# Gated recurrence with a routed expert layer: block table read four entries at a time, and the token sums of the last tiles placed anew

**Trace summary.** How to read it: one execution, slowest core, us unless ns; L and a number is a source line. 1 busy time by engine, 2 the same in 40 slices (tenths; PEclk the granted TensorE clock), 3 DMA queues, 4 the chain that set the end, 5 groups by cost and what they waited for, 6 DMA issues and landing times.

```text
span 442.0 us, 9449 instructions
## 1 busy us (share of the span) xinstructions
PE 375.2 (85%) x2120; PEld 301.4 (68%) x2121; DVE 295.6 (67%) x1017; ACT 261.1 (59%) x585; POOL 228.5 (52%) x242
## 2 busy tenths in 40 slices
PE   2877786963989888998899999999799979996944
PEld 1643354653664754556799999999799969996933
DVE  3768598999988936861455555555477747674882
ACT  2679787767486125111677776777677747772710
POOL 2000000661777777777776666666476636662550
PEclk9996968795596668999999999999999989996986
DMA  7990000130324999636576666666898688878825
GB/s 249 401 350 3 0 0 1 61 119 0 120 105 166 383 430 393 231 133 217 189 222 199 193 182 201 183 199 187 250 300 293 193 273 250 277 202 270 276 52 186
DMA packets 41852, 87.72 MB, mean 198 GB/s; under 512 B 7204, under 2 KB 32295, under 8 KB 41296
## 3 DMA queue, kind: packets, MB, share of 16 engines
q1 hardware_dynamic: 28384, 54.77, 38.1%
q0 software_dynamic: 10704, 30.07, 18.5%
q10 hardware_dynamic: 2720, 2.40, 1.6%
HBM read 49.81 MB, written 39.71 MB: 203 GB/s over the span
## 4 chain that ended last, share of the span: by engine, by line
PE 60%; DVE 13%; DMA 8%; ACT 8%; issue 6%; DVEq 2%; ACTq 2%; SPq 1%; POOL 0%; POOLq 0%
PE PS L1348 19%; PE PS L1355 9%; PE PS L1236 6%; PE PS L1214 6%; DMA payload_and_xn_t<-choice_rows 5%; PE PS L1340 5%; PE PS L1168 4%; PE PS L1287 3%; PE PS L1191 2%; DMA resid<-in_x 2%; DVE st L713 2%; PE PS L1206 2%; PE PS L1204 2%; DVEq L1073 1%; ACTq L654 1%
## 5 line engine op out<-in xcount | busy, mean ns | idle before, releaser
L454 POOL DMA_INDIRECT bucket_rows<-payload_and_xn_t,dest x96 | 99.4, 1035 | 116.5 <-DVE dest L916 88.1
L1348 PE MATMUL PS<-block_rows_t,block_gate_up_weights 128*128 128x128 f32 x1016 | 137.3, 279 | 0.1
L1348 PEld LDWEIGHTS PS<-block_rows_t,block_gate_up_weights 128*128 128x128 f32 x1016 | 126.0, 195 | 1.1 <-ACT block_rows_t L661 0.7
L656 ACT ACTIVATE block_gate_up_weights<-expert_weights 128x512 f32 x127 | 80.2, 631 | 35.0 <-issue 28.5
L1355 PE MATMUL PS<-expert_weights,block_hidden_t 128*128 x254 | 78.2, 390 | 9.8 <-DVE block_hidden_t L1079 9.7
L470 POOL DMA_INDIRECT choice_rows<-block_out_s,block_meta x64 | 63.9, 999 | 43.3 <-issue 25.8
L661 ACT ACTIVATE block_rows_t<-PS 128x256 f32<-128x256 f32 x127 | 46.4, 366 | 18.7 <-PE PS L1340 18.7
L1074 DVE COPY block_meta<-block_rows_s 128x2 f32 x127 | 23.2, 182 | 47.7 <-issue 47.5
L1079 DVE TENSOR_TENSOR block_hidden_t<-block_silu_t,PS 128x128 f32<-128x128 f32 x127 | 36.3, 286 | 24.4 <-ACT block_silu_t L648 21.6
L1340 PE MATMUL PS<-ident,block_rows_s 128*128 128x128 f32 x254 | 49.3, 276 | 1.5 <-DVE resid L957 1.3
L1108 DVE TENSOR_TENSOR resid<-resid,payload_and_xn_t 128x256 f32<-128x256 f32 x90 | 38.1, 424 | 15.6 <-DMA payload_and_xn_t<-choice_rows 14.5
(11 more groups left out here) (212 smaller groups left out, 508.1 us busy)
## 6 DMA issues: line engine op xcount, KB each, us to landing
block_rows_s<-bucket_rows SPq DMA_DIRECT2D x127, 160.0 KB
payload_and_xn_t<-choice_rows SPq DMA_DIRECT2D x16, 768.0 KB, 6.0
bucket_rows<-pad_rows SPq DMA_DIRECT2D x1, 5120.0 KB, 25.7
expert_weights<-in_experts SPq DMA_DIRECT2D x1, 4224.0 KB, 13.9
expert_weights<-in_experts SPq DMA_DIRECT2D x1, 3456.0 KB, 15.8
expert_weights<-in_experts SPq DMA_DIRECT2D x1, 2688.0 KB, 18.2
resid<-in_x SPq DMA_DIRECT2D x4, 512.0 KB, 9.6
expert_weights<-in_experts SPq DMA_DIRECT2D x1, 1920.0 KB, 15.2
```

The lines of the kernel that those rows point to most:

```text
L454: nc.gpsimd.indirect_dma_start(out=bucket_ap[:, :], out_offset=bass.IndirectOffsetOnAxis(ap=dest[:, t, k:k + 1], axis=0), in_=PAY[:, t, :] ...
L656: A(ws[:, r, :], W[:, bass.ds(first, KD * 2 * P)], ACT.Copy)
L1348: ins = mm(PS[:, 2 + r, g * P:(g + 1) * P], ws[:, r, (2 * k + g) * P:(2 * k + g + 1) * P], xT[:, r, k * P:(k + 1) * P], start=(k == 0), st ...
```

**Timings so far.**

| what | us |
|---|---|
| time, median of 3 | 440.63 |
| profiled execution, its own time | 444.08 |
| its span in the profile | 442.0 |
| busy in the span: PE, DVE, ACT, POOL | 375.2, 295.6, 261.1, 228.5 |
| first block's transposes on PE | 211.44 |
| last block's gate and up on PE begin | 422.43 |
| last scatter of choices issued by POOL | 427.27 |
| last two tiles' choice loads issued from | 429.55 |
| tile 14 summed on PE from | 433.99 |
| tile 15 summed on DVE from | 436.03 |

**Computes.**

```python
x = x + recurrence(layernorm(x), W_in, b_in, W_gx, b_gx, W_ga, b_ga, a_real, a_imag, W_out, b_out)
xf = layernorm(x).reshape(-1, 256)                      # 2048 tokens
w, idx = gate(xf, gate_w)                               # 6 of 32 experts for each token
c = zeros((T, E)).at[arange(T)[:, None], idx].add(w)
g = einsum('td,eid->tei', xf, w11)                      # inner width 128
u = einsum('td,eid->tei', xf, w33)
y = einsum('tei,te,edi->td', silu(g) * u, c, w22)
x = x + y + (silu(xf @ sw1.T) * (xf @ sw3.T)) @ sw2.T
```

**Change tried.** The block table is read with one load into four registers on SyncE, ScalarE, VectorE and TensorE, at every fourth step, where each step had a load of its own; TensorE has two banks of four. VectorE makes one add in a step with adds (before, two from tile 8 on); tile 8's adds begin at step 114 (before 113), tile 9's at step 120 (before 117); tiles 10 and 11 are added behind the last block. TensorE sums tiles 12, 13 and 14 in three PSUM banks, tile 15 stays with VectorE. The choices of tiles 14 and 15 are read in three transfers of two choices each, each with a semaphore. ScalarE stores tiles 0 to 9 and 12 to 14, SyncE 10, 11 and 15. At which block a tile's choices are loaded (`LOAD_AT`) is unchanged.

```diff
--- before.py
+++ after.py
@@ -57,10 +57,13 @@
     VE = EARLY_PHASES * E
     FAR = float(1 << 22)
     RING = 6
-    PE_SUM = NT - 2
+    PE_SUMS = (12, 13, 14)
+    PE_SUM_BANKS = (4, 5, 0)
+    PIECES = 3
+    IN_PIECES = (14, 15)
     LOAD_AT = {0: 70, 1: 73, 2: 76, 3: 79, 4: 94, 5: 97, 6: 100, 7: 103, 8: 117, 9: 119, 10: 121, 11: 123}
-    ADD_AT = {0: 66, 1: 72, 2: 78, 3: 84, 4: 90, 5: 96, 6: 102, 7: 108, 8: 113, 9: 117, 10: 121, 11: 125}
-    ADD_RATE = {n: 1 if n < 8 else 2 for n in range(NT)}
+    ADD_AT = {0: 66, 1: 72, 2: 78, 3: 84, 4: 90, 5: 96, 6: 102, 7: 108, 8: 114, 9: 120}
+    QUADS = 4
 
     xt_d = x.rearrange("b (t p) d -> b p t d", p=P)
     out_d = out.rearrange("b (t p) d -> (b t) p d", p=P)
@@ -178,7 +181,6 @@
                         (2, 0): (0, 1), (2, 1): (4, 5), (3, 0): (0, 1), (3, 1): (4, 5)}
         after_loop = xs[:, :, :].rearrange("p s r -> p (s r)")
         PROD = [after_loop[:, n * SEQ:(n + 1) * SEQ] for n in range(4)]
-        SUMMED = after_loop[:, 0:D]
         scratch = [0]
 
         def table_scratch(n):
@@ -271,6 +273,7 @@
         s_y = sem("block_out")
         s_ys = [sem(f"block_scattered{i}") for i in range(NY)]
         s_cin = [sem(f"choices_loaded{i}") for i in range(NT)]
+        s_piece = {(n, q): sem(f"choice_piece{n}_{q}") for n in IN_PIECES for q in range(PIECES)}
         s_fin = sem("token_tile_summed")
         s_sump = sem("token_tile_psum")
         s_fin_act = sem("token_tile_summed_act")
@@ -376,12 +379,16 @@
 
             rows_scattered(0, EARLY_CHUNK + 1)
 
+            first_rows = [sp.alloc_register(f"first_row{q}") for q in range(QUADS)]
+
             def load_block(j, slot, taken):
 
+                if slot % QUADS == 0:
+                    sp.reg_load(first_rows, tabs[0:1, bass.ds(j, QUADS)])
                 if taken is not None:
                     sp.wait_ge(s_xtp, taken)
                     sp.wait_ge(s_meta, taken)
-                row = sp.value_load(tabs[0:1, bass.ds(j, 1)], min_val=0, max_val=E * CAP - P)
+                row = sp.snap(first_rows[slot % QUADS], min_val=0, max_val=E * CAP - P)
                 sp.dma_start(xs[:, slot, :], bucket_ap[bass.ds(row, P), :]).then_inc(s_xs[slot], 16)
 
             def load_choices(n):
@@ -390,7 +397,14 @@
                     sp.wait_ge(s_resid, B)
                 else:
                     sp.wait_ge(s_fin, n - RING + 1)
-                sp.dma_start(RINGS[:, n % RING].rearrange("p k d -> p (k d)"), choice_t[NT - 1 - n]).then_inc(s_cin[n], 16)
+                ring = RINGS[:, n % RING].rearrange("p k d -> p (k d)")
+                if n in IN_PIECES:
+                    part = TOPK * D // PIECES
+                    for q in range(PIECES):
+                        sp.dma_start(ring[:, q * part:(q + 1) * part],
+                                     choice_t[NT - 1 - n][:, q * part:(q + 1) * part]).then_inc(s_piece[n, q], 16)
+                else:
+                    sp.dma_start(ring, choice_t[NT - 1 - n]).then_inc(s_cin[n], 16)
 
             for j in range(EARLY_BLOCKS):
                 load_block(j, j % NXS, j - NXS + 1 if j >= NXS else None)
@@ -407,11 +421,12 @@
             for n in range(NT):
                 if n not in LOAD_AT:
                     load_choices(n)
-            for n in range(NT):
-                if n not in LOAD_AT and n != PE_SUM:
-                    sp.wait_ge(s_fin, n + 1 if n < PE_SUM else n)
+            by_vector = [n for n in range(NT) if n not in PE_SUMS]
+            for n in by_vector:
+                if n not in ADD_AT:
+                    sp.wait_ge(s_fin, by_vector.index(n) + 1)
                     sp.dma_start(out_d[n], resid[:, n, :]).then_inc(s_out, 16)
-            sp.wait_ge(s_out, 16 * (NT - len(LOAD_AT) - 1))
+            sp.wait_ge(s_out, 16 * (len(by_vector) - len(ADD_AT)))
 
 
         @block.gpsimd
@@ -647,13 +662,14 @@
                 act.wait_ge(s_gup, j + 1)
                 A(sg[:, r, :], PS[:, 2 + r, 0:P], ACT.Silu).then_inc(s_sg, 1)
 
-            expert = act.alloc_register("expert_of_block")
-
-            def weights(j, r):
-
-                act.reg_load(expert, tabs[0:1, bass.ds(j + P, 1)])
-                first = act.snap(expert, min_val=0, max_val=(E - 1) * EW)
-                A(ws[:, r, :], W[:, bass.ds(first, KD * 2 * P)], ACT.Copy)
+            experts_of = [act.alloc_register(f"expert_of_block{q}") for q in range(QUADS)]
+
+            def weights(j, u):
+
+                if u % QUADS == 0:
+                    act.reg_load(experts_of, tabs[0:1, bass.ds(j + P, QUADS)])
+                first = act.snap(experts_of[u % QUADS], min_val=0, max_val=(E - 1) * EW)
+                A(ws[:, u % 2, :], W[:, bass.ds(first, KD * 2 * P)], ACT.Copy)
 
             def rows_t(j, r):
 
@@ -667,7 +683,7 @@
 
             def step(s, u):
                 if not isinstance(s, int) or s < BLOCKS:
-                    weights(s, u % 2)
+                    weights(s, u)
                     rows_t(s, u % 2)
                 if not isinstance(s, int) or 1 <= s <= BLOCKS:
                     silu(s - 1, (u - 1) % 2)
@@ -688,16 +704,17 @@
             stored = 0
             for s in range(UNROLL_AT, BLOCKS + 2):
                 step(s, s)
-                if stored in ADD_AT and ADD_AT[stored] + TOPK // ADD_RATE[stored] + 1 <= s:
+                if stored in ADD_AT and ADD_AT[stored] + TOPK + 1 <= s:
                     store(stored)
                     stored += 1
-            for n in range(stored, len(LOAD_AT)):
+            for n in range(stored, len(ADD_AT)):
                 store(n)
-            act.wait_ge(s_sump, 1)
-            A(SUMMED, PS[:, 0, 0:D], ACT.Copy).then_inc(s_fin_act, 1)
-            act.wait_ge(s_fin_act, 1)
-            act.dma_start(out_d[PE_SUM], SUMMED).then_inc(s_out_act, 16)
-            act.wait_ge(s_out_act, 16 * (len(LOAD_AT) + 1))
+            for q, n in enumerate(PE_SUMS):
+                act.wait_ge(s_sump, q + 1)
+                A(resid[:, n, :], PS[:, PE_SUM_BANKS[q], 0:D], ACT.Copy).then_inc(s_fin_act, 1)
+                act.wait_ge(s_fin_act, q + 1)
+                act.dma_start(out_d[n], resid[:, n, :]).then_inc(s_out_act, 16)
+            act.wait_ge(s_out_act, 16 * (len(ADD_AT) + len(PE_SUMS)))
 
 
         @block.vector
@@ -1065,12 +1082,17 @@
             shared_out(2)
             shared_out(3)
 
-            def take_meta(j, row, slot, loads, scattered):
+            columns = [dve.alloc_register(f"pair_column{q}") for q in range(QUADS)]
+
+            def take_meta(j, u, row, slot, loads, scattered):
+
+                if u % QUADS == 0:
+                    dve.reg_load(columns, tabs[0:1, bass.ds(j + 2 * P, QUADS)])
 
                 if scattered is not None:
                     dve.wait_ge(s_ys[slot], scattered)
                 dve.wait_ge(s_xs[row], loads)
-                col = dve.value_load(tabs[0:1, bass.ds(j + 2 * P, 1)], min_val=D, max_val=D + 2 * (E - 1))
+                col = dve.snap(columns[u % QUADS], min_val=D, max_val=D + 2 * (E - 1))
                 V.tensor_copy(meta[:, slot, :], xs[:, row, bass.ds(col, 2)]).then_inc(s_meta, 1)
 
             def hidden(j, r):
@@ -1096,13 +1118,14 @@
                         loads, scattered = 16 * (j // NXS + 1), 16 * (j // NY) if j >= NY else None
                     else:
                         loads, scattered = (s - u) * (16 // NXS) + 16 * ((u - 1) // NXS + 1), (s - u) * (16 // NY) + 16 * ((u - 1) // NY)
-                    take_meta(j, (u - 1) % NXS, (u - 1) % NY, loads, scattered)
-
-            adds = {"done": 0}
+                    take_meta(j, u - 1, (u - 1) % NXS, (u - 1) % NY, loads, scattered)
 
             def add_choice(n, k):
 
-                if k == 0:
+                if n in IN_PIECES:
+                    if k % (TOPK // PIECES) == 0:
+                        dve.wait_ge(s_piece[n, k // (TOPK // PIECES)], 16)
+                elif k == 0:
                     dve.wait_ge(s_cin[n], 16)
                 c.wait()
                 ins = TT(resid[:, n, :], resid[:, n, :], RINGS[:, n % RING, k, :], AD)
@@ -1110,7 +1133,6 @@
                     ins.then_inc(s_fin, 1)
                 else:
                     c.add(ins)
-                adds["done"] += 1
 
             for s in range(LP + 1):
                 step(s, s)
@@ -1119,14 +1141,13 @@
                     step(i + u, u + 1)
             for s in range(UNROLL_AT + 1, BLOCKS + 2):
                 step(s, s)
-                for n in range(NT):
-                    if n in ADD_AT and ADD_AT[n] <= s < ADD_AT[n] + TOPK // ADD_RATE[n]:
-                        for _ in range(ADD_RATE[n]):
-                            add_choice(*divmod(adds["done"], TOPK))
-            while adds["done"] < PE_SUM * TOPK:
-                add_choice(*divmod(adds["done"], TOPK))
-            for k in range(TOPK):
-                add_choice(NT - 1, k)
+                for n in ADD_AT:
+                    if ADD_AT[n] <= s < ADD_AT[n] + TOPK:
```

(36 more changed lines are left out.)

**Estimate beforehand.** The prediction took TensorE as the block loop's limit. Its terms, 3.3 + 0.9 + 3.0 = 7.2 us, led from 440.6 us to 433.4 us, with a range of 429.5 to 438 us.

**Effect.** The kernel now needs 2.6% less time.

The kernel after takes 429.5 us (median of 10 runs, 428.78 to 432.83); the kernel before, on the same chip, 440.7 us (10 runs). The ratio is 0.974, with a 95% interval of 0.970 to 0.978: faster, by 11.2 us where 7.2 us were forecast, at the lower edge of the forecast range. The profiled execution took 432.15 us, with a span of 430.1 us (before 444.08 and 442.0 us), so the two profiles differ by 11.9 us, much as the medians do. Some executions are over 1.5% slower than the fastest of the same kernel: ratios are taken without them, medians with them.

What follows compares the result with a forecast made beforehand.

Steps and rivals of the forecast that it cites:

- The failed step: Block loop: TensorE is the limit, so register loads on SyncE, VectorE and ScalarE mostly fill slack.
- the exception only near tile 8: Near 400 us: tile 8's choices land late, VectorE waits 3.28 us, TensorE issues 41 matmuls instead of 79; 4.8 us lost.
- the loads with 0.4 us: Before tile 8's choice transfer: SyncE is freed from a register load, about 0.4 us.
- The step about tile 8: Tile 8's first add one step later, SyncE freed of a load: wait falls to about 1.4 us, 3.3 us saved.
- The clock loss: Near 400 us: TensorE's granted clock of 0.66; part of this loss was to go, within the 3.3 us saved.
- The 0.9 us of the last block: Last block: without two adds (0.88 us) before VectorE's last product, the last scatter can start about 0.9 us earlier.
- The tail: Last two tiles: with thirds, two of six adds follow the last landing; end from landing + 6.0 to + 3.0 us, 3.0 saved.
- The other side: Four-register loads take about four times one load, every fourth step 0.3 us longer, smaller reads land late: 446 us; slower 0.04.

**Why the prediction was right in direction and too small.**

**The main cause of the measured gain is that three transfers hold up the block loop less.** Before, SyncE read one register of the block table for each block and had little time to spare, and the 768 KB transfers with the choices of token tiles 0, 4 and 8 came late. VectorE stood 2.98, 3.96 and 3.28 us in front of them, in the middle of its work on the blocks, and TensorE ran dry behind it for 2.26, 3.26 and 3.42 us. With nothing changed but those three transfers issued two blocks earlier, the kernel took 431.55 us beside 441.99 us (ratio 0.9756), and TensorE had no gap at the first two places. With four registers per load and nothing else it took 432.47 us beside 442.49 us (0.9747), and the waits were 1.97, 2.03 and 2.31 us. With the whole change they are 2.15, 2.11 and 1.82 us, and the time is 0.974 of before.

The profiles of these runs agree on where in the loop the time is won. From VectorE's copy of the scores of block 0 to that of block 60, and from there to the last, block 126, in us:

| kernel | first 60 blocks | next 66 blocks |
|---|---|---|
| before | 92.8 | 117.5 |
| four registers per load on TensorE, ScalarE and VectorE | 92.9 | 113.7 |
| four registers per load on SyncE | 92.5 | 110.1 |
| four registers per load on all four engines | 92.5 | 108.3 |
| before, with the three transfers two blocks earlier | 92.4 | 105.3 |
| after | 92.4 | 105.9 |

At 1.545 us a block, 66 blocks take 102.0 us. Of the 15.5 us that the kernel before needs beyond that, TensorE's three gaps are 8.9 us, and its slow matmuls behind the gaps at tiles 4 and 8 are 4.9 us: one block in 3.25 us and two in 6.33 us, where 1.545 and 3.09 us are usual. In the kernel after these gaps are 2.9 us together, and the clock stays at 1.00 behind them. The profile of the kernel before is 3.4 us above that kernel's median, so the second column shows more between it and the others than the medians do: with the three computing engines' loads alone the ratio is 0.9972.

How much of it is lateness of SyncE is less sharp. Set against VectorE's copies of blocks 60, 84 and 108, the three transfers leave 0.9, 0.6 and 0.2 us earlier after the change. At tile 4 the transfer is also faster: from its issue to VectorE's add it is 7.0 us before and 5.3 us after. Why is not shown.

**The failed step: that the register loads mostly fill slack, with the exception only near tile 8.** It was read off TensorE, which was busy for all of the 10 us at 380 us. But the windows at 310, 350 and 360 us, of the same kernel, showed 60, 56 and 62 matmuls where 79 fit, and the forecast used none of them. The loads on SyncE did not lie in slack: with the loads shortened on SyncE alone the kernel took 434.86 us (0.9854), with them shortened on the three other engines and not on SyncE 438.78 us (0.9972). The forecast credited the loads with 0.4 us, and alone they take 11.2 us by the ratio, 10.0 us by the medians. From block 60 to block 108, with tiles 0 and 4 and without tile 8, it forecast nothing; there the loop went from 82.7 to 77.5 us in the profiles, and to 76.5 us with the loads alone.

**The step about tile 8 was right, with its size too small.** Its wait was forecast to fall from 3.28 to 1.4 us and fell to 1.82 us. The clock loss was expected to go only in part; it went wholly. The window from 400 to 410 us has 79 matmuls at a clock of 1.00, where it had 41 at 0.66. From block 108 to the last the loop went from 34.7 to 28.4 us, 6.3 us where 3.3 us were forecast for the tile. The add's later place is enough for the shorter wait: with one register per load and all else of the change kept it was 1.82 us too, at a clock of 1.00. With four registers per load alone it was 2.31 us, the clock from 390 to 400 us was 0.83, and the stretch took 31.8 us.

**The 0.9 us of the last block were won on VectorE and lost on GpSimd.** From the end of TensorE's last gate-and-up matmuls to VectorE's start on the last product it was 2.5 us before (423.54 to 426.00) and is 1.6 us after (412.45 to 414.03), 0.9 us as forecast. But GpSimd issues its scatters 1.3 to 1.5 us apart and was the one behind: from that start to the last scatter it was 1.3 us (427.27) and is 2.4 us (416.47).

**The tail was over-estimated: 3.0 us forecast, 1.1 us in the profiles.** TensorE did what was said: it summed tile 14 at a clock of 1.00 and was done at 424.97 us, before the last landing. But VectorE had four adds (1.87 us) behind the last landing that it waited for, not two (0.9 us). And six issues with the waits repeated between the two tiles (from 418.89 us to 421.07 us, where the third that VectorE waited for last was issued) made the first issue to the last landing 7.1 us, where it was 6.5 us. The end is 4.0 us behind the landing, not 3.0 us. Read whole instead, the last two tiles gave 430.18 us and a ratio of 0.9733, so the thirds are not seen in the time.

**The sum.** The parts of the change other than the register loads, run without them, gave 0.9824 of the time before, or 7.8 us (3.7 to 11.9 us); the forecast had 6.8 us for them. The two are close, but by luck: of the forecast's terms the 3.0 us of the tail came to 1.1 us, and the 0.9 us of the last block did not reach the last scatter. What was missing was the loads' effect on tiles 0 and 4, and at tile 8 it overlaps with that of the add's new place: alone the loads give 11.2 us, together the parts give 11.5 us by the ratio. Why so little is added is not settled; for each part alone the interval is near plus or minus 4 us. Both act on tile 8's wait, and that much of the overlap is seen.

**The other side did not come.** Four registers in one load were said to cost perhaps four times one load. SyncE's load of four took 308 ns and its load of one 329 ns; ScalarE's took 318 and 286 ns.

The Trainium skill, "DMA: Bandwidth & Descriptors", section "Rules for kernel authors", advises to issue a transfer early, compute, and wait on its semaphore late. The run with the three transfers two blocks earlier agrees, with its 431.55 us beside 441.99 us. The same page's section on latency and other measured facts puts the floor of a `tensor_load` at about 600 ns; here the medians of a load of one register from the block table in SBUF were 286 to 329 ns, and the measurement decides.

**What to carry to other kernels.**

An engine that only issues transfers belongs to the pipeline. Compare its time per step with the step, and count its waits: an issuing engine that hardly waits for its consumer (here 6.7 us in 77) has nothing to spare, and what it sends between the steps can come late too. Before sizing a change, walk the whole loop in equal windows and count instructions, for a window where the bottleneck is busy tells nothing of the others. And when a cheap instruction is made cheaper, look for the wait that it feeds; moving the three transfers themselves two blocks earlier gave the same 10 us here. The two together were not run, though waits of about 2 us are left in the kernel after. There is a bound to it: when tile 4's transfer was moved, it left at 347.09 us, as soon as the last scatter of its rows had landed.

**What was not expected of the hardware.**

**The clock makes a wait dearer than its length.** TensorE's matmuls of the kernel before at tile 4's first add:

```profile
360.32 1.22 PE L1355 MATMUL PS<-expert_weights,block_hidden_t 128*128 x2 [3.26 <-DVE block_hidden_t L1079]
361.32 0.64 PE L1340 MATMUL PS<-ident,block_rows_s 128*128 128x128 f32 x2
361.75 1.82 PE L1348 MATMUL PS<-block_rows_t,block_gate_up_weights 128*128 128x128 f32 x8
363.41 0.60 PE L1355 MATMUL PS<-expert_weights,block_hidden_t 128*128 x2
```

Behind 3.26 us without work the two output matmuls took 1.22 us, and 0.60 us one step later, back at 2.4 GHz. At tile 8 it is the same; here the kernel before, then the kernel after:

```profile
401.54 1.21 PE L1355 MATMUL PS<-expert_weights,block_hidden_t 128*128 x2 [3.42 <-DVE block_hidden_t L1079]
```

```profile
395.41 0.69 PE L1377 MATMUL PS<-expert_weights,block_hidden_t 128*128 x2 [0.74 <-DVE block_hidden_t L1101]
```

Before, behind 3.42 us, the mean clock from 401.5 to 408 us was 0.52, near 1.2 GHz, with 26 matmuls in those 6.5 us where 50 are issued in 6.6 us of the kernel after. The wait at tile 0, 2.26 us, left the clock at 1.00. After the change TensorE stood 1.14, 1.02 and 0.74 us there, and no clock was lost. It was not always the longer gap that was followed by slow matmuls: in the run with four registers per load on all engines but SyncE, 2.50 us at tile 0 was followed by slow matmuls (1.21 us for the two), and 2.90 us at tile 4 was not (0.69 us). With four registers on all engines 2.19 us at tile 8 was followed by them as well (1.10 us, and a mean clock of 0.83 from 390 to 400 us). The Trainium skill, "TensorE: Matmul & The Clock Gate", section "What's actually happening", says that the throttled state is the default and that activity lifts it; these rows agree with that.

**Four registers come at the price of one.** One load of four entries took 308 ns on SyncE (one entry: 329 ns) and 318 ns on ScalarE (286 ns), so 127 loads became 32 of the same length.
